# A transformer block with two small expert layers on eight cores: weighing the experts' hidden values instead of their outputs, and a new order of all queues

## The chip, the cores and the metric

The kernel runs on all 8 cores of one Trainium2 chip. Each core works on one of eight sequences of 1024 tokens with 128 features, alone; nothing is exchanged between cores. The metric is the device time of the slowest core in microseconds (us). A core has TensorE (PE, matmuls, results in PSUM banks), VectorE (DVE), ScalarE (ACT), GpSimd (POOL) and SyncE (SP, which here only issues DMAs). Each engine runs its own queue strictly in order and waits on semaphores.

## The reference, cut to what matters

```python
def ffn(x):                        # x: tokens x 128, 8 experts
    scores = x @ gate_w + gate_b
    comb = the two best scores of each token, 0 elsewhere   # n x 8
    h = maximum(einsum('nd,edh->neh', x, w1) + b1, 0)
    eo = einsum('neh,ehd->ned', h, w2) + b2
    return einsum('ne,ned->nd', comb, eo)

def attention(x):                  # RWKV-like
    x_sh = x shifted by one token
    k, v = (x*tm + x_sh*(1-tm)) @ W.T;  r = sigmoid(...) @ Wr.T
    a, b = e1*a + e2*v_t, e1*b + e2     # a scan over the tokens
    return ((a / b) * r) @ Wo.T + bo

x = x + 0.5 * ffn(layernorm(x))
x = x + attention(layernorm(x))
x = x + 0.5 * ffn(layernorm(x))
```

## The kernel before, in words

A core's 1024 tokens are four **units** of 256 tokens (two tiles of 128). A unit passes through FFN 0, attention and FFN 1. The eight experts are four **pairs**, so there are 32 pair steps, j = 16 f + 4 u + p for layer f, unit u and pair p.

The work is cut into named steps (`up.17`, `relu.17`, `down.17`, `norm_ffn1.1`), and one long string, `ORDER`, lists them all. `walk` goes through that string once for each engine and issues the step's instructions that this engine has. So the string sets the order of every queue, and semaphores do the rest.

The steps of a pair in an FFN: `up` (TensorE, L821 to L825): y is split into a rounded and a rest part, and so is w1, so that each expert takes three fast matmuls of 256 columns, six for a pair, into one of two Z banks. `relu` (ScalarE, L465) adds b1 and writes H. `down` (TensorE, L854): H times w2, four float32 matmuls for a pair, which are eight passes, into one of two O banks. Then each expert's output has to be weighed by the token's own `comb` value, which lies on the partitions there. This is `sum`, in three forms: the 20 pairs of `ACT_PAIRS` are weighed by ScalarE into S (L483, four instructions for a pair), the 6 of `VEC_PAIRS` by VectorE into S (L665), and GpSimd adds each of them up in two steps, `fold` (L404) and `join` (L413). The other six pairs are weighed and summed by VectorE (L685).

Around it: `stat`, `mom` (VectorE), `rstd` (GpSimd) and `norm` (VectorE, L565) are the layer normalization; `yT` a transpose on TensorE, `hi` (ScalarE) and `lo` (VectorE) the split of y. The choice of experts runs `score` (TensorE), `sc`, `best`, `pick` (L607), `rest`, `comb` (L623), `combH` (L632), `combL` (L640), all VectorE; `combT` and `bias` (L836) bring comb times b2, and `xb` (L648) adds it to x. Attention of a unit is `y2T`, `y2`, `diff` (L695), `mix_k`, `mix_v`, `mix_r` (L701), `k`, `v`, `r` (TensorE), `dec` (ScalarE), `ev`, two scans, two reciprocals, `wkv` (L708), `wkvr` (L747), `o` and `x2`.

TensorE warms up with 9 matmuls of an identity (L777) while the loads run. One bank of PSUM each is Z0, Z1, O0, O1, TR, SM, KR and V.

## Time and profile before

| | us |
|---|---|
| device time, median of 3 runs | 100.15 (98.89 to 101.15) |
| the profiled execution, span of its slowest core (6) | 97.8 |
| spans of its eight cores | 95.3 to 97.8 |
| VectorE busy | 78.7 |
| ScalarE busy | 62.6 |
| GpSimd busy | 55.4 |
| TensorE busy | 81.5 |

Busy time is the time in which an engine executes at least one instruction; TensorE's matmuls are pipelined, so its figure holds much overlap and says little on how many more it could take. The number of its passes and the distance between their starts say more. The span runs from a core's first instruction to its last; the device time has a little more around it.

### The profile page before, as it was taken

Reading aid. Unit: us, or ns where it says so; the run is one execution under the profiler, and the core shown is the slowest. Engines: PE = TensorE matmul, PEld = TensorE weight load, DVE = VectorE, ACT = ScalarE, POOL = GpSimd, SP = SyncE. Lnnn points to the kernel's source line nnn. Section 1 sums busy time; section 2 is a strip of 40 time slices with the busy share of each in tenths; the row PEclk is TensorE's granted clock in tenths of the full one; section 3 lists DMA queues with packets and bytes.
Section 4 is the critical chain, followed back from the end, with each engine's and each line's share of the span. In section 5 each row is a group of like instructions: output and inputs, shape, how many; then the busy total and the mean of one; then the engine's idle time right before and its main releaser. Section 6 shows DMA issues by size and latency. Waiting matters only on the chain.

```text
span 97.8 us, 2017 instructions; the slowest of 8 cores (95.3 to 97.8 us)
## 1 busy us (share of the span) xinstructions
PE 81.5 (83%) x580; PEld 75.4 (77%) x580; DVE 78.7 (80%) x276; ACT 62.6 (64%) x191; POOL 55.4 (57%) x93
## 2 busy tenths in 40 slices
PE   3950899993999989797999898898949997988960
PEld 3930899892899979696798797797929995987940
DVE  0335684599757999999999999999999889575981
ACT  6003257674238849977799879788939934991510
POOL 5210343566535742996199986996373957399200
PEclk9998557999859999999999999999999999999999
DMA  2999300000000000000000000000001000010201
GB/s 51 62 240 343 108 0 0 3 7 0 0 0 0 3 0 0 7 3 0 0 0 3 0 0 7 0 0 0 0 0 57 7 0 0 0 57 0 60 0 54
DMA packets 2987, 2.62 MB, mean 27 GB/s; under 512 B 240, under 2 KB 2464, under 8 KB 2976
## 3 DMA queue, kind: packets, MB, share of 16 engines
q1 hardware_dynamic: 2560, 2.28, 9.2%
q10 hardware_dynamic: 416, 0.21, 1.3%
q8 instruction: 5, 0.08, 0.4%
q14 instruction: 6, 0.05, 0.2%
HBM read 1.96 MB, written 0.52 MB: 25 GB/s over the span
## 4 chain that ended last, share of the span: by engine, by line
DVE 31%; PE 13%; issue 6%; POOL 2%; DVEq 0%; POOLq 0%
PE O L854 6%; DVE Y_ffn L565 4%; DVE rcp L730 3%; DVE B_ L722 2%; DVE OUT L685 2%; DVE mixed_k L701 2%; DVE mixed_r L701 2%; DVE X L754 2%; DVE A_ L722 2%; POOL rstd_ffn L395 1%; DVE st_ffn L548 1%; PE Z L821 1%; DVE diff L695 1%; DVE picks L607 1%; DVE rest L615 1%
## 5 line engine op out<-in xcount | busy, mean ns | idle before, releaser
L854 PE MATMUL O<-w_f,H 128*128 128x128 f32 x252 | 34.6, 283 | 0.0
L854 PEld LDWEIGHTS O<-w_f,H 128*128 128x128 f32 x252 | 31.9, 197 | 0.6 <-ACT H L465 0.2
L465 ACT ACTIVATE H<-Z,pack 128x256 f32<-128x256 f32 x64 | 26.6, 487 | 8.6 <-PE Z L825 8.6
L404 POOL TENSOR_TENSOR fold_pair<-S 128x256 f32<-128x256 f32 x26 | 19.9, 765 | 12.8 <-ACT S L483 10.3
L821 PE MATMUL Z<-y_hi,w_hi 128*128 128x256 f32 x64 | 22.6, 353 | 3.7 <-ACT y_hi L447 3.7
L483 ACT ACTIVATE S<-O,comb 128x128 f32<-128x128 f32 x80 | 22.7, 373 | 1.7 <-PE O L854 1.4
L825 PE MATMUL Z<-y_lo,w_hi 128*128 128x256 f32 x64 | 19.1, 299 | 0.0
L822 PE MATMUL Z<-y_hi,w_lo 128*128 128x256 f32 x64 | 19.1, 298 | 0.0
L821 PEld LDWEIGHTS Z<-y_hi,w_hi 128*128 128x128 f32 x64 | 13.1, 205 | 4.4 <-ACT y_hi L447 4.0
L822 PEld LDWEIGHTS Z<-y_hi,w_lo 128*128 128x128 f32 x64 | 13.3, 208 | 0.2
L825 PEld LDWEIGHTS Z<-y_lo,w_hi 128*128 128x128 f32 x64 | 13.1, 205 | 0.0
L413 POOL TENSOR_TENSOR joined<-fold_pair,joined 128x256 f32<-128x256 f32 x13 | 10.3, 792 | 0.9
L393 POOL TENSOR_SCALAR var_eps_ffn<-mv_ffn 128x2 f32<-128x2 f32 x8 | 2.2, 281 | 14.8 <-DVE mv_ffn L557 14.7
L565 DVE TENSOR_SCALAR Y_ffn<-X,mv_ffn,rstd_ffn 128x128 f32<-128x128 f32 x16 | 8.3, 557 | 0.3 <-POOL rstd_ffn L395 0.3
L730 DVE RECIPROCAL rcp<-B_ 128x128 f32<-128x128 f32 x8 | 7.3, 925 | 0.0
L548 DVE BATCH_NORM_STATS2 st_ffn<-X 128x6 f32<-128x128 f32 x16 | 3.8, 280 | 3.6 <-DMA X<-x 3.6
L395 POOL TENSOR_TENSOR rstd_ffn<-var_eps_ffn,minus_half 128x2 f32<-128x2 f32 x8 | 5.8, 730 | 0.7
L447 ACT ACTIVATE y_hi<-TR 128x256 fp32r<-128x256 f32 x8 | 3.1, 384 | 4.8 <-PE TR L784 4.8
L648 DVE TENSOR_TENSOR XB<-SM,X 128x256 f32<-128x256 f32 x8 | 3.3, 409 | 3.4 <-PE SM L836 3.4
L437 ACT ACTIVATE w_hi<-w_f 128x256 fp32r<-128x256 f32 x4 | 1.6, 412 | 6.5 <-DMA w_f<-w 6.5
L784 PE MATMUL TR<-ident,Y_ffn 128*128 128x128 f32 x16 | 3.6, 310 | 2.5 <-DVE Y_ffn L565 2.5
L777 PE MATMUL O<-ident 128*128 128x128 f32 x18 | 4.2, 430 | 1.6 <-POOL ident L383 1.6
(99 smaller groups left out, 149.7 us busy)
## 6 DMA issues: line engine op xcount, KB each, us to landing
w_f<-w SPq DMA_DIRECT2D x2, 256.0 KB, 6.8
w_f<-w SPq DMA_DIRECT2D x1, 512.0 KB, 8.6
X<-x SPq DMA_DIRECT2D x3, 128.0 KB, 6.6
out<-OUT SPq DMA_DIRECT2D x3, 128.0 KB, 1.8
att_T<-att_w SPq DMA_DIRECT2D x1, 256.0 KB, 6.6
X<-x ACTq DMA_DIRECT2D x1, 128.0 KB, 7.2
out<-OUT SPq DMA_DIRECT2D x2, 64.0 KB, 1.6
pack<-packed ACTq DMA_DIRECT2D x1, 78.5 KB, 3.6
```

What stands on the lines that cost most here:

```text
L395: nc.gpsimd.tensor_tensor(rstd[k][:, n], var_eps[k][:, n], minus_half[:], ALU.pow).then_inc(rstd_made[k], 1)
L404: nc.gpsimd.tensor_tensor(fold_pair[:, n % S_RING].rearrange("p c d -> p (c d)"), S[:, n % S_RING, 0], S[:, n % S_RING, 1], ALU.add).then_ ...
L413: nc.gpsimd.tensor_tensor(sum_after(j)[0], fold_pair[:, n % S_RING], base, ALU.add).then_inc(pair_joined, 1)
L465: last = nc.scalar.activation(H[:, j % H_RING, toks(k)], Z[j % Z_RING][:, toks(k)], ACT.Relu, bias=b1_col[:, e:e + 1])
L483: last = nc.scalar.activation(S[:, n % S_RING, k, c * P:(c + 1) * P], O[j % O_RING][:, at:at + P], ACT.Copy, scale=comb[f][:, t, e:e + 1])
L548: last = nc.vector.bn_stats(st[k][:, n], LN[k][:, n])
L565: last = nc.vector.tensor_scalar(Y[k][:, n], LN[k][:, n], mv[k][:, n, 0:1], rstd[k][:, n:n + 1], ALU.subtract, ALU.mult)
L730: nc.vector.reciprocal(rcp[:, n], B_[:, n]).then_inc(rcp_made, 1)
L821: nc.tensor.matmul(z, w1_hi[:, e], y_hi[f][:, toks(u)], start=True, stop=False)
L822: nc.tensor.matmul(z, w1_lo[:, e], y_hi[f][:, toks(u)], start=False, stop=False)
L825: last = nc.tensor.matmul(z, w1_hi[:, e], y_lo[f][:, toks(u)], start=False, stop=True)
L854: last = nc.tensor.matmul(o_bank(j, c, k)[:, at:at + P], H[:, j % H_RING, at:at + P], w2_f[:, PAIR * p + k], start=True, stop=True)
```

## The change

The kernel is written anew in these points, and `ORDER` is another string throughout.

1. Units are of two styles. In `late` units (FFN 0 unit 0, FFN 1 unit 3) outputs are weighed behind `down`, now all by VectorE's `sum`. In the six `early` units the hidden values H are weighed ahead of `down`, and TensorE adds all eight experts and the bias up in one O bank. One addition `res` on VectorE then takes the place of all sums.
2. For this, a token's weight must stand on every partition. `comb` is transposed (`cT`), copied by ScalarE (`cC`), written by an SP DMA to DRAM (`cbW`, 8 rows of 1 KB) and read back by SP DMAs (`cbR`, one for each pair) that broadcast 2 KB to all 128 partitions, 256 KB into CB.
3. In an early unit pairs 0 and 1 are *straight*: VectorE's `vw` takes max(z, -b1) times the weight straight out of the Z bank, with no relu; the term b1 times w2 that is left out is added to b2 by a matmul, `bcor`. Pairs 2 and 3 go through ScalarE's relu, and GpSimd's `pw` multiplies their 512 columns by the weights in place.
4. The choice of experts replaces everything but the two best by 0 in one step (L653), so `pick`, `rest`, `combH` and `combL` are gone. The experts stand in reverse order in the inputs.
5. All 24 tiles are normalized by ScalarE, from a shift that GpSimd makes; `diff` and `wkv` run on GpSimd.
6. Three Z banks; `k` and `v` share one bank AT. `bias` and `cT` run as float32 matmuls by tile. w1 comes in three loads in place of two, and five more identity matmuls stand behind the first transpose.

```diff
-Z_RING = 2
-H_RING = 8
+Z_RING = 3
+H_RING = 16
+CB_RING = 3
+KEEP_WARM = 5
+STYLE = (('late', 'early', 'early', 'early'), ('early', 'early', 'early', 'late'))
+STRAIGHT = ((2, 2, 2, 2), (2, 2, 2, 2))
...
+            def write_weights(f):
+                def step(u):
+                    sp.wait_ge(combT_made[f], nth(f"cC{f}", u))
+                    sp.dma_start(weights_dram[f * UNITS + u], combT[f][:, u]).then_inc(weights_out[f][u], 16)
+            def broadcast_weights(j):
+                sp.wait_ge(weights_out[f][u], 16)
+                if n >= CB_RING:
+                    sp.wait_ge(*hidden_done(i))
+                sp.dma_start(CB[:, n % CB_RING, PAIR * p:PAIR * (p + 1)].rearrange("p e t -> p (e t)"),
+                             rows.unsqueeze(0).to_broadcast([P, PAIR * UNIT])).then_inc(cb_in[n % CB_RING][p], 16)
...
-                nc.gpsimd.tensor_tensor(fold_pair[:, n % S_RING].rearrange("p c d -> p (c d)"), S[:, n % S_RING, 0], S[:, n % S_RING, 1],
-                                        ALU.add).then_inc(pair_folded, 1)
...
+            def weigh(j):
+                pool.wait_ge(relu_made, nth("relu", j))
+                pool.wait_ge(*cb_landed(j))
+                nc.gpsimd.tensor_tensor(hidden, hidden, CB[:, cb_slot(f, u), PAIR * p:PAIR * (p + 1)].rearrange("p e t -> p (e t)"),
+                                        ALU.mult).then_inc(pool_weighed, 1)
...
+            def weigh_straight(j):
+                dve.wait_ge(z_full, nth("up", j))
+                dve.wait_ge(*cb_landed(j))
+                for k in range(PAIR):
+                    last = nc.vector.scalar_tensor_tensor(out=h_slot(j)[:, toks(k)], in0=z_bank(j)[:, toks(k)], scalar=neg_b1[:, e:e + 1],
+                                                          in1=CB[:, cb_slot(f, u), e], op0=ALU.max, op1=ALU.mult)
+                last.then_inc(straight_made, 1)
...
+            def add_ffn(f, src, dst):
+                    dve.wait_ge(down_done, max(nth("down", j) for j in pairs))
+                    nc.vector.tensor_tensor(flat(dst[:, here(u)]), o_bank(f"bias{f}", u)[:, 0:UNIT], flat(src[:, here(u)]),
+                                            ALU.add).then_inc(res_made[f], 1)
...
 def down(j):
+                if early(f, u):
+                    into = o_bank(f"bias{f}", u)
+                    for c in range(TILES):
+                        for k in range(PAIR):
+                            last = nc.tensor.matmul(into[:, c * P:(c + 1) * P], h_slot(j)[:, k * UNIT + c * P:k * UNIT + (c + 1) * P],
+                                                    w2_f[:, PAIR * p + k], start=False, stop=final and k == PAIR - 1, skip_group_check=True)
```

A piece of the new string around the first early unit (unit 1 of FFN 0), with other words left out: `cC0.1 yT0.3 sum.3 up.5 cbW0.1 ... rsum.0 ... score0.2 ... up.11 ... cbR.4 ... bcor.0 ... up.4 b2v.0 cT0.2 bias0.1 vw.4 ... y2T.0 ... bias0.2 pw.6 down.4 vw.5 score0.3 pw.7 up.8`.

VectorE before, where the experts of unit 1 of FFN 0 are chosen (`best` are the eight scores in order, `comb` the weights that are left):

```order
L587 SCALAR_TENSOR_TENSOR sc_part<-SM,half_bias 128x16
L590 SCALAR_TENSOR_TENSOR sc<-SM,sc_part 128x2x8
L565 TENSOR_SCALAR Y_ffn<-X,mv_ffn,rstd_ffn 128x128 x2
L599 MAX best<-sc 128x8 x2
L607 COPY picks<-best 128x2x2
L615 MATCH_REPLACE rest<-picks,sc 128x14 x2
L537 TENSOR_TENSOR u_minus_w<-pack 128x1
L538 TENSOR_TENSOR w_minus_u<-pack 128x1
L539 TENSOR_SCALAR neg_2w<-pack 128x1
L632 TENSOR_TENSOR comb_split<-sc,rest 128x2x16
L623 TENSOR_TENSOR comb<-sc,rest 128x16
L640 TENSOR_TENSOR comb_split<-comb,comb_split 128x16
```

VectorE after, where the experts of units 2 and 3 of FFN 0 are chosen (Z is what `up` left in PSUM, CB the broadcast weights):

```order
L630 SCALAR_TENSOR_TENSOR sc_part<-SM,half_bias 128x16
L633 SCALAR_TENSOR_TENSOR sc<-SM,sc_part 128x2x8
L641 MAX best<-sc 128x8 x2
L653 MATCH_REPLACE comb<-best,sc 128x10 x2
L580 TENSOR_TENSOR b_v<-SM,b_f 8x128
L678 SCALAR_TENSOR_TENSOR H<-Z,neg_b,CB 128x256 x4
L630 SCALAR_TENSOR_TENSOR sc_part<-SM,half_bias 128x16
L633 SCALAR_TENSOR_TENSOR sc<-SM,sc_part 128x2x8
```

The choice now ends with L653, and the two straight pairs of unit 1 stand between two choices; a normalization stands in VectorE's queue no more.

TensorE before, behind the last `up` of unit 1 of FFN 0 (`w_f,H` is a down step, `comb_split` the transpose of comb, `b_split` the bias):

```order
L854 MATMUL O<-w_f,H 128x128 x4
L807 MATMUL SM<-ident,comb_split 48x128
L854 MATMUL O<-w_f,H 128x128 x4
L836 MATMUL SM<-b_split,combT 128x256
L784 MATMUL TR<-ident,Y_ffn 128x128 x2
```

TensorE after, behind `up.4`, where the first early unit's outputs begin (L824 is the transpose of comb, L866 the bias of an early unit, L885 its down step):

```order
L824 MATMUL SM<-ident,comb 8x128 x2
L866 MATMUL O<-b_v,combT 128x128 x2
L800 MATMUL TR<-ident,Y_L 128x128 x2
L866 MATMUL O<-b_v,combT 128x128 x2
L885 MATMUL O<-w_f,H 128x128 x4
L814 MATMUL SM<-gate_pair,y_hi 128x16
L815 MATMUL SM<-gate_pair,y_lo 128x8
```

Down steps of an early unit follow the bias in the same bank; the first of them waits for `vw.4`, and the next unit's scores stand behind it.

## Rows read from the trace of the kernel before

**Rows 1.** The page, part 1: busy us of each engine, share, instructions.

```profile
PE 81.5 (83%) x580; PEld 75.4 (77%) x580; DVE 78.7 (80%) x276; ACT 62.6 (64%) x191; POOL 55.4 (57%) x93
```

**Rows 2.** The page, part 2: VectorE's busy tenths in 40 slices.

```profile
DVE  0335684599757999999999999999999889575981
```

**Rows 3.** The middle stretch: length; PE, PEld, DVE, ACT, POOL busy; PEclk, DMA share, GB/s.

```profile
24.40:73.00 48.60, 43.94 (x320) 40.34 (x321) 46.00 (x152) 37.85 (x118) 33.24 (x48) 0.96 0.00 1
```

**Rows 4.** The chain that ended last, in order of time: start us, us, what.

```profile
85.23 0.18 DVE sc_part L587
...
88.38 0.29 PE SM L807
88.67 0.94 PE O L854 x8
89.61 0.31 PE SM L836
...
90.36 0.12 PE Z L825
```

**Rows 5.** Groups of VectorE: count | busy us, mean ns | idle before.

```profile
L565 DVE TENSOR_SCALAR Y_ffn<-X,mv_ffn,rstd_ffn 128x128 f32<-128x128 f32 x16 | 8.3, 557 | 0.3 <-POOL rstd_ffn L395 0.3
L665 DVE TENSOR_TENSOR S<-O,comb 128x512 f32<-128x512 f32 x6 | 4.1, 678 | 0.1
L565 DVE TENSOR_SCALAR Y_ln<-X,mv_ln,rstd_ln 128x128 f32<-128x128 f32 x8 | 4.0, 535 | 0.0
L607 DVE COPY picks<-best 128x4 f32<-128x4 f32 x8 | 3.7, 460 | 0.1
L648 DVE TENSOR_TENSOR XB<-SM,X 128x256 f32<-128x256 f32 x8 | 3.3, 409 | 3.4 <-PE SM L836 3.4
L695 DVE TENSOR_TENSOR diff<-yT 128x256 f32<-128x256 f32 x4 | 2.6, 648 | 0.0
L640 DVE TENSOR_TENSOR comb_split<-comb,comb_split 128x16 fp32r<-128x16 f32 x8 | 2.3, 290 | 0.3
L708 DVE TENSOR_TENSOR wkv<-A_,rcp 128x256 f32<-128x256 f32 x4 | 2.1, 536 | 0.1
L623 DVE TENSOR_TENSOR comb<-sc,rest 128x16 f32<-128x16 f32 x8 | 2.0, 254 | 0.0
```

**Rows 6.** Groups: the nearest to the new operations, and what ScalarE and GpSimd lose.

```profile
L483 ACT ACTIVATE S<-O,comb 128x128 f32<-128x128 f32 x80 | 22.7, 373 | 1.7 <-PE O L854 1.4
L404 POOL TENSOR_TENSOR fold_pair<-S 128x256 f32<-128x256 f32 x26 | 19.9, 765 | 12.8 <-ACT S L483 10.3 <-DVE S L665 2.4
L685 DVE SCALAR_TENSOR_TENSOR OUT<-O,comb,OUT 128x128 f32<-128x128 f32 x12 | 3.5, 344 | 0.6 <-PE O L854 0.5
L747 DVE SCALAR_TENSOR_TENSOR wkvr<-KR,r_half_sum,wkv 128x256 f32<-128x256 f32 x4 | 1.9, 480 | 0.1
```

**Rows 7.** TensorE's timeline: start us, us, what, [idle before <- releaser].

```profile
10.17 0.58 PE L821 MATMUL Z<-y_hi,w_hi 128*128 128x256 f32 x1 [3.72 <-ACT y_hi L447]
24.41 0.29 PE L807 MATMUL SM<-ident,comb_split 128*48 128x128 f32 x1 [1.56 <-DVE comb_split L640]
```

**Rows 8.** The page, part 6: DMA issues, KB each, median us to landing.

```profile
w_f<-w SPq DMA_DIRECT2D x2, 256.0 KB, 6.8
out<-OUT SPq DMA_DIRECT2D x3, 128.0 KB, 1.8
```

**Rows 9.** Spans and mean granted TensorE clock of two cores.

```profile
core 0: 95.6 us, clock 1.000
core 6: 97.8 us, clock 0.948
```

**Rows 10.** Timelines of GpSimd and VectorE around 18.5 us.

```profile
18.26 0.74 POOL L404 TENSOR_TENSOR fold_pair<-S 128x256 f32<-128x256 f32 x1 [2.73 <-ACT S L483]
19.08 0.73 POOL L413 TENSOR_TENSOR joined<-fold_pair,XB 128x256 f32<-128x256 f32 x1
...
18.45 1.44 DVE L565 TENSOR_SCALAR Y_ffn<-X,mv_ffn,rstd_ffn 128x128 f32<-128x128 f32 x2
```

More of the change, by code:

```diff
@@ L46 @@
-x1b.0 dec.0 relu.10 scanB.0 rstd_ln.1 v.0 up.11 down.10 ev.0 combH0.3 tanh.0 norm_ln.1 combL0.3 combT0.3 fold.8
-join.8 sum.9 y2T.1 fold.9 scanA.0 relu.11 rcp0.0 up.12 join.9 down.11 sum.10 r.0 rcp1.0 fold.10 up.13 y2.1 relu.12
-join.10 diff.1 sum.11 wkv.0 wkvr.0 o.0 combC0.3 mix_k.1 mix_r.1 k.1 x2.0 mix_v.1 bias0.3 stat_ffn1.0 relu.13 fold.11
-down.12 join.11 tanh.1 stat_ln.2 mom_ffn1.0 xb0.3 mom_ln.2 dec.1 sum.12 rstd_ffn1.0 v.1 up.14 up.15 relu.14 ev.1
-rstd_ln.2 scanB.1 norm_ffn1.0 fold.12 down.13 rcp0.1 norm_ln.2 x1b.1 relu.15 yT1.0 hi1.0 lo1.0 join.12 sum.13
@@ L66 @@
+pw.26 relu.28 down.25 sc1.3 best1.3 down.24 comb1.3 pw.27 down.26 up.29 up.30 relu.29 down.27 relu.30 cT1.3 down.28
+res1.2 cC1.3 store.2 bias1.3 down.29 xb1.3 sum.28 up.31 sum.29 down.30 relu.31 sum.30 down.31 sum.31 store.3
 """
@@ L91, in nth, with early @@
-    def nth(bank, step, unit):
-        return bank_uses[bank].index((step, unit)) + 1
     def split(j):
         return j // (UNITS * PAIRS), j // PAIRS % UNITS, j % PAIRS
-    LAST = 2 * UNITS * PAIRS - 1
-    def on_pool(j):
-        return j in ACT_PAIRS or j in VEC_PAIRS
-    def place(j, pairs):
-        return sum(i < j for i in pairs)
-    def pool_pairs(j):
-        return place(j, ACT_PAIRS) + place(j, VEC_PAIRS)
-    def vec_steps(j):
-        first = j - j % (UNITS * PAIRS)
-        return PAIR * TILES * sum(not on_pool(i) for i in range(first, j))
+    def early(f, u):
+        return STYLE[f][u] == "early"
@@ new lines, in straight, with nth, nth_of, halves_inverted @@
+    def straight(j):
+        f, u, p = split(j)
+        return early(f, u) and p < STRAIGHT[f][u]
+    def nth(name, i):
+        return [n for s, n in order if s == name].index(i) + 1
+    def nth_of(names, name, i):
+        return [s for s in order if s[0] in names].index((name, i)) + 1
+    def halves_inverted(u):
+        return max(nth_of(("rcp0", "rcp1"), f"rcp{k}", u) for k in range(TILES))
+    EMPTIES = {
+        "TR": {"yT0": "lo0", "yT1": "lo1", "y2T": "y2", "o": "x2"},
+        "SM": {"score0": "sc0", "score1": "sc1", "cT0": "cC0", "cT1": "cC1", "bcor": "b2v", "bias0": "xb0", "bias1": "xb1"},
+        "AT": {"rsum": "rsumC", "kv": "wkvr"},
+    }
@@ new lines, in fills @@
+    def fills(bank_name, step, unit):
+        if step in ("bias0", "bias1") and early(int(step[-1]), unit):
+            return False
+        return step in EMPTIES[bank_name]
+    bank_uses = {b: [s for s in order if fills(b, *s)] for b in EMPTIES}
+    z_uses = [j for s, j in order if s == "up"]
+    o_uses = [(s, i) for s, i in order if s in ("bias0", "bias1") and early(int(s[-1]), i) or s == "down" and not early(*split(i)[:2])]
+    cb_uses = [(int(s[-1]), i) for s, i in order if s in ("cbW0", "cbW1")]
@@ new lines, in sums, with o_emptied, ffn_made @@
+        def sums(j):
+            f = split(j)[0]
+            mine = [i for s, i in order if s == "sum" and split(i)[0] == f]
+            return PAIR * TILES * mine.index(j)
+        def o_emptied(step, i):
+            if step == "down":
+                return sum_step[split(i)[0]], sums(i) + PAIR * TILES
+            f = int(step[-1])
+            return res_made[f], nth(f"res{f}", i)
+        def ffn_made(f, u):
+            if early(f, u):
+                return res_made[f], nth(f"res{f}", u)
+            return sum_step[f], sums((f * UNITS + u + 1) * PAIRS - 1) + PAIR * TILES
@@ L678, in weigh_and_sum @@
-                last_of = {c: 0 if p == 0 or on_pool(j - 1) else at - TILES + c + 1 for c in range(TILES)}
+                dst, made, at = (X1, OUT)[f], sum_step[f], sums(j)
+                by_tile = f == 1 and p == PAIRS - 1
+                dve.wait_ge(down_done, nth("down", j))
+                if p == 0:
+                    dve.wait_ge(comb_made[f], nth(f"comb{f}", u))
+                    dve.wait_ge(xb_made[f], nth(f"xb{f}", u))
+                steps = [(k, c) for c in range(TILES) for k in range(PAIR)] if by_tile else [(k, c) for k in range(PAIR) for c in range(TILES)]
@@ L785, in step @@
                     last.then_inc(tr_full, 1)
+                    if name == "yT0" and u == 0:
+                        for _ in range(KEEP_WARM):
+                            nc.tensor.matmul(O[0][:, 0:P], ident[:], ident[:], start=True, stop=True)
                 return step
```

695 lines of the change are left out of this document (336 added, 359 removed).

## The prediction

> **What bounds the kernel now.** First the busy shares of the page [rows 1]: VectorE 80%, TensorE 83%, ScalarE 64%, GpSimd 57%. No engine stands out, so the mean has to be taken apart. VectorE's slices [rows 2] show why: it is mostly at 3 to 8 tenths in the first thirteen slices of 2.45 us, at 9 and more in each of the next eighteen, and lower again behind them. The middle stretch says the same in microseconds [rows 3]: from 24.4 to 73.0 us VectorE is busy for 46.00 of 48.60 us, and TensorE runs 320 passes. A pass through TensorE at full clock costs 0.12 us, which the chain shows both for a pass of w1 and for the eight passes of one pair's down step (0.94 us, so 0.12 each) [rows 4]. So TensorE has 320 x 0.12 = 38.4 us of real work in those 48.6 us and is kept waiting for about 10 of them. The chain's last part, from 85 us on, is VectorE's selection of the two best experts (85.23 to 88.38 us) and then TensorE's down and up steps. Hence three stages: a front to 24.4 us (loads, a slow clock, short chains), a middle bound by VectorE, and a tail bound by TensorE and one selection chain.
>
> The profiled execution's span is 97.8 us, the median of the runs 100.15 us; 2.35 us lie around the span, and I keep them.
>
> **What VectorE loses and gains.** Gone from its queue, each with its busy time [rows 5]: all 24 normalizations (8.3 + 4.0), eight `picks` copies (3.7), the weighing of six pairs into S (4.1), the small subtractions around `comb` (2.3 and 2.0, and eight more of the latter's kind, 2.0), `diff` (2.6) and `wkv` (2.1), and six of eight `XB` additions (6 x 0.41 = 2.5). Sum 33.6 us. New on it: `vw`, 12 pairs of two instructions that read 256 columns of PSUM and a weight from SBUF. The trace has no such row; the lower bound is an addition of that width (0.41, the `XB` row), the upper is twice the 128-wide sum (0.69); I take the nearest, `wkvr` with the same form and width at 0.48, so 24 x 0.48 = 11.5 us. Six `res` additions at 0.41 make 2.5. Two units keep the old way and are now summed on VectorE throughout, 32 sums against 24, 8 x 0.344 = 2.8 [rows 6]. Small preparations 0.4. Sum 17.2 us. VectorE goes from 78.7 to about 62.3 us. The order rows show it locally: from a score to `comb` stand two kinds of work where six stood, and the new `H` rows come in.
>
> **What the other engines get.** ScalarE loses 80 weighings (22.7) and 24 of 64 relus, and gains 24 normalizations, which with the weighing's 0.373 for the same shape are 9.0 us; relus of twice that width cost no less each, so these two cancel at least. It ends near 40 us and has room [rows 1, 6]. GpSimd loses 26 folds (19.9) and the 26 joins of like length (about 20). It gains 12 multiplications of 512 columns; a fold of 256 takes 0.765, so one takes between 0.77 and 1.53, and I take 1.45, since fold time is mostly per column: 17.4 us. With four `diff` and four `wkv` (6) and 24 tiny shifts (6) it ends near 45 us [rows 6].
>
> TensorE gets more work. Bias: 16 matmuls of two passes for 8 single ones of 0.31 (32 x 0.12 - 8 x 0.31 = 1.4 us); the transposes of `comb`, 16 for 8 (1.0); `bcor`, 4 matmuls of two passes (1.0) [rows 4]. That is +3.4 us; the five KEEP_WARM matmuls lie in the 3.72 us in which TensorE waits for the first y_hi and cost nothing [rows 7] (they would cost 1.2 us if y_lo came at once).
>
> **The new wait.** A straight pair now waits for a weight that goes ScalarE, SP queue, DRAM, SP queue, SBUF. Behind `vw.4` on VectorE stand `vw.5`, the scores of unit 3 and the mixes of attention; for `vw.4` waits TensorE's `down.4`, and behind that `score0.3` and `up.8`. Z banks add to this: `up.8` takes the bank that `vw.5` empties. The trace prices the write by the nearest stores, 128 KB in 1.8 us; a broadcast of 256 KB lies between that and the 6.8 us that a weight load of 256 KB took in the crowded front [rows 8]. The queues are empty when the broadcasts run (a DMA share of 0.00 in the middle stretch [rows 3]), so I take 2.2 us, near the lower end. With 0.45 us for an issue the first weight is there 1.8 + 0.45 + 2.2 = 4.4 us after the copy `cC0.1`. TensorE's cover between `cC0.1` and `down.4` is 3 ups of 6 passes, a score of 4, bcor 8, two bias steps of 4, and three pairs of transposes: 44 passes, 5.3 us. So it is hidden, with 0.9 us to spare; without that cover the whole 4.4 us would be seen. Later units have more work between.
>
> The Trainium skill, "DMA: Bandwidth & Descriptors", section "Anatomy of one DMA", puts a transfer at a fixed 2.0 us plus bytes over 436 GB/s; by that figure, an estimate, the write and the broadcast would take 2.0 + 2.6 us, or 5.0 with the issue, still under the cover. Such a DMA is in no row of this trace.
>
> **The sum, stage by stage.** Front: VectorE's selection chain made TensorE wait 1.56 us at 24.41 [rows 7]; it is shorter by picks, comb_split and comb. But unit 0's sums all fall to VectorE. I take -1.0. Middle: VectorE's share of the 16.4 us is 46.0/78.7, 9.6, so it needs about 36.5 us; TensorE needs 38.4 plus two thirds of 3.4, 40.7. TensorE becomes the tighter one, and the two are so close that neither will be filled: VectorE was filled to 95% where the next engine was 8 us behind, here the next is 4 behind, and I take 92%, 40.7/0.92 = 44.2, so -4.4. Tail: the last selection chain (3.15 us from 85.23 to 88.38) falls to some 1.1, but TensorE has the rest of its extra work and a sum by tile at the end; I take -0.6. Together -6.0: 97.8 - 6.0 = 91.8 us of span, and 94.2 us with what lies around it.
>
> **The rivals.**
> Better filled. If TensorE's in-order queue fits the others' as well as VectorE's did (95% of 40.7, so 42.8), the front loses the slow clock too (core 0 at clock 1.000 took 95.6, core 6 at 0.948 took 97.8 [rows 9]), 91.8 - 1.4 - 2.2 = 88.2, time 90.5. Against it: five extra matmuls cover only one gap of TensorE.
>
> Blocked by GpSimd's long operation. A normalization of two tiles that starts at 18.45 takes 1.44 us, while GpSimd runs from 18.26 to 19.00 and, with the join behind it, to about 19.8 [rows 10]; its row's mean is 0.557. VectorE was made to wait for whole GpSimd operations. The changed kernel has twelve operations twice as long, and 20 of VectorE's (12 mixes, 8 scans) have two operands in SBUF. If each waited for half of one, 20 x 0.73 = 14.5, VectorE would be back at 77, and the span at 96 to 97: time about 98.5. For it: those rows. Against it: GpSimd holds such operations in 27 of some 90 us, not always.
> The Trainium skill, "SBUF — State Buffer", section "SBUF: two separate sides", says that the port pair VectorE and GpSimd share is an exclusive lock for the whole instruction, for VectorE's 2-port modes and its instructions with two SBUF inputs. By that rule, the trace agrees (1.44 us), this rival is the cost of the change.
>
> Weights late (the slower side). Eight cores read the same few KB of DRAM 128 times over. It decides from a write and a read of more than 5.3 us together. At 6.8 us for the read the first early unit waits 1.8 + 0.45 + 6.8 - 5.3 = 3.8 us, six units at 1.7 to 3.8 make some 10, time 104.
>
> Waits in TensorE's order. Straight pairs hold a Z bank until VectorE, in order, gets to them, where a relu on a half idle ScalarE freed it. Twelve such pairs at 0.5 us (one VectorE instruction ahead) take back the 6 us: time about 100, no gain at all. For it: VectorE, though lighter, is still busy for two thirds.
>
> **How the numbers follow.** Forecast 0.58; better filled 0.12; blocked 0.10; late weights 0.10; waits in the order 0.10. Predicted 94.2 us. The range runs from 89.5 (the better case with a little to spare) to 101.5, which holds the blocked case and the waits, and leaves out the late weights and the edges, under 2 in 10. About 2% is what can be told from no change here, 98.1 to 102.2 us. Faster: 0.58 + 0.12 and half of what the blocked case holds, 0.75. Within 2%: 0.12. Slower: 0.13, the late weights and a part of the waits.
>
> **What would show it.** VectorE busy near 63 us and its eighteen nines in a row broken; GpSimd's `H` rows at 1.4 to 1.5 us; CB landing in 2 to 3 us, and no idle time of VectorE put down to CB; TensorE's 630 or so passes closer together, 73 passes or more per 10 us in the middle; ScalarE near 40 us. Mixes and scans above 0.9 us would show the lock; idle of `O<-w_f,H` behind `H` of VectorE would show the waits in the order. The prediction is wrong if the middle stays at 48 us.

## The result, and the profile after

The changed kernel took 108.12 us (median of 4 runs, 106.79 to 109.27); the kernel before took 99.69 us beside it. The ratio is 1.083, with a 95% interval of 1.0752 to 1.0908: slower by 8%, where 94.2 us, a ratio of about 0.94, was forecast. The profiled execution's span is 105.8 us against 97.8. Here and below a median is over all runs, while ratios and intervals leave out the slow ones, in which mostly the four cores of one die ran over 1% longer than the other four at a lower clock.

The page of the changed kernel, part 1 (busy us of each engine, which answers to [rows 1]), three lines of its part 2 (40 slices of 2.65 us: busy tenths, clock in tenths, GB/s of the DMA), its chain that ended last by engine and line, and the groups that wait for a broadcast:

```profile
PE 88.9 (84%) x630; PEld 81.2 (77%) x630; DVE 65.0 (61%) x240; ACT 43.7 (41%) x110; POOL 44.1 (42%) x86
...
PE   3956899999979947999968893499999999799960
...
PEclk9999999999999995579999999556999999999996
...
GB/s 77 98 201 327 23 0 0 3 9 94 305 22 245 137 51 294 55 3 0 0 0 6 0 6 84 310 2 0 3 156 284 12 57 336 56 6 8 42 0 50
...
PE 33%; DMA 20%; DVE 14%; POOL 14%; issue 11%; ACT 3%; SPq 2%; DVEq 0%; POOLq 0%
DMA CB<-weights_dram 10%; PE O L885 8%; DMA X<-x 6%; PE O L892 5%; PE Z L847 4%; DMA weights_dram<-combT 4%; DVE X L697 3%; PE Z L848 3%; PE Z L851 3%; POOL rstd L445 2%; POOL shift_L L449 2%; POOL H L458 2%; SPq L409 2%; DVE H L678 1%; POOL rstd_L L445 1%
...
L458 POOL TENSOR_TENSOR H<-H,CB 128x512 f32<-128x512 f32 x12 | 15.3, 1286 | 11.2 <-DMA CB<-weights_dram 9.5
...
L678 DVE SCALAR_TENSOR_TENSOR H<-Z,neg_b,CB 128x256 f32<-128x256 f32 x24 | 10.4, 474 | 7.7 <-DMA CB<-weights_dram 4.8
```

The engine sums came out as forecast: VectorE 65.0 us (62.3), ScalarE 43.7 (40), GpSimd 44.1 (45), 630 passes on TensorE. What each engine has to do was forecast rightly, and what the program makes of it was not. The chain holds two kinds of DMA that did not exist before, with 14% of the span; TensorE has holes at 38 and at 64 to 68 us; and behind each of them the clock falls (slices 16 to 18 and 26 to 28).

The changed kernel's chain where the second early unit waits (start us, us, what), its timeline of SP there, and the time from issue to landing of all 24 broadcasts:

```profile
26.76 2.79 DMA weights_dram<-combT
30.88 6.78 DMA CB<-weights_dram
37.74 0.88 DVE H L678 x2
```

```profile
26.76 0.28 SPq L397 DMA_DIRECT2D weights_dram<-combT  x1
29.57 1.74 SPq L409 DMA_DIRECT2D CB<-weights_dram  x4
```

```profile
DMA to landing us min/median/max: 3.3/4.2/6.8
```

From the write's issue at 26.76 to the weight at 37.66 us lie 10.9 us: 2.79 for a write of 8 KB, 1.3 until SP has issued three broadcasts and comes to the one that the chain runs through (30.88), and 6.78 for that one to land. It is `cbR.8`, which `vw.8` waits for first of all and which the new string issues last of the four (`cbR.9`, `cbR.11`, `cbR.10`, `cbR.8`). Another order of the four was not tried.

The forecast of 4.4 us under a cover of 5.3 was made for the first early unit. There the trip was late by little (SP, then VectorE, then TensorE):

```profile
21.26 0.30 SPq L397 DMA_DIRECT2D weights_dram<-combT  x1
22.67 2.46 SPq L409 DMA_DIRECT2D CB<-weights_dram  x4
```

```profile
27.19 0.88 DVE L678 SCALAR_TENSOR_TENSOR H<-Z,neg_b,CB 128x256 f32<-128x256 f32 x2 [1.60 <-DMA CB<-weights_dram]
```

```profile
28.21 1.13 PE L885 MATMUL O<-w_f,H 128*128 128x128 f32 x8 [0.24 <-DVE H L678]
```

From the write's issue to the first weighing are 5.9 us here; VectorE waited 1.60 us for the weight, and TensorE 0.24 before `down.4` and 0.79 before `up.8` (on core 4 these last were 2.01). On the eight cores this stretch took 4.9 to 5.9 us in the first early unit and 7.0 to 11.0 in the second.

The middle stretch of the changed kernel, which answers to [rows 3], and two parts of it (length; PE, PEld, DVE, ACT, POOL busy; PEclk, DMA share, GB/s):

```profile
24.40:73.00 48.60, 40.60 (x264) 36.51 (x262) 33.20 (x104) 19.62 (x50) 26.93 (x41) 0.86 0.28 88
```

```profile
38.50:47.00 8.50, 7.64 (x38) 7.23 (x39) 6.09 (x16) 1.27 (x3) 4.80 (x7) 0.60 0.43 123
60.00:76.00 16.00, 12.68 (x76) 11.36 (x76) 13.33 (x46) 7.82 (x21) 8.87 (x16) 0.79 0.22 67
```

TensorE gets 264 passes done where it got 320 before. Behind the late weight it runs at a granted clock of 0.60, 38 passes in 8.5 us. The wait thus costs twice: once while TensorE stands still, and once while it runs at the lower of its two levels, 1.2 in place of 2.4 GHz. Of the eight cores only this one and core 4 fall to the low clock between 28 and 52 us, and they are the two slowest: 105.8 and 104.9 us, the others 99.7 to 102.8.

### The profile page after: what moved, and what is told of

Same layout as the page of the kernel before. It is cut to its first block, busy times and chain, and to the rows that moved or that the text cites. A ratio compares the mean times of both kernels' runs of the same rounds, so it can differ in the third digit from the quotient of the medians.

```text
span 105.8 us, 2008 instructions; the slowest of 8 cores (99.7 to 105.8 us)
## 1 busy us (share of the span) xinstructions
PE 88.9 (84%) x630; PEld 81.2 (77%) x630; DVE 65.0 (61%) x240; ACT 43.7 (41%) x110; POOL 44.1 (42%) x86
## 4 chain that ended last, share of the span: by engine, by line
PE 33%; DMA 20%; DVE 14%; POOL 14%; issue 11%; ACT 3%; SPq 2%; DVEq 0%; POOLq 0%
DMA CB<-weights_dram 10%; PE O L885 8%; DMA X<-x 6%; PE O L892 5%; PE Z L847 4%; DMA weights_dram<-combT 4%; DVE X L697 3%; PE Z L848 3%; PE Z L851 3%; POOL rstd L445 2%; POOL shift_L L449 2%; POOL H L458 2%; SPq L409 2%; DVE H L678 1%; POOL rstd_L L445 1%
## 5 line engine op out<-in xcount | busy, mean ns | idle before, releaser
L885 PE MATMUL O<-w_f,H 128*128 128x128 f32 x192 | 26.7, 293 | 0.8 <-DVE H L678 0.8
L885 PEld LDWEIGHTS O<-w_f,H 128*128 128x128 f32 x192 | 25.4, 209 | 1.8 <-issue 1.2
L523 ACT ACTIVATE H<-Z,pack 128x256 f32<-128x256 f32 x40 | 16.4, 470 | 20.9 <-PE Z L851 20.9
L847 PE MATMUL Z<-y_hi,w_hi 128*128 128x256 f32 x64 | 20.7, 324 | 2.3 <-DVE H L678 2.1
L458 POOL TENSOR_TENSOR H<-H,CB 128x512 f32<-128x512 f32 x12 | 15.3, 1286 | 11.2 <-DMA CB<-weights_dram 9.5
L678 DVE SCALAR_TENSOR_TENSOR H<-Z,neg_b,CB 128x256 f32<-128x256 f32 x24 | 10.4, 474 | 7.7 <-DMA CB<-weights_dram 4.8
L501 ACT ACTIVATE Y<-X,shift,rstd 128x128 f32<-128x128 f32 x16 | 7.0, 487 | 9.6 <-POOL shift L449 9.6
L591 DVE BATCH_NORM_STATS2 st<-X 128x6 f32<-128x128 f32 x16 | 3.8, 283 | 5.8 <-DMA X<-x 5.8
L800 PE MATMUL TR<-ident,Y 128*128 128x128 f32 x16 | 3.3, 289 | 4.3 <-ACT yT L528 2.5
L464 POOL TENSOR_TENSOR X1B<-X,pack 128x256 f32<-128x256 f32 x4 | 2.7, 681 | 10.0 <-DVE X L697 6.0
L445 POOL TENSOR_TENSOR rstd<-var_eps,minus_half 128x2 f32<-128x2 f32 x8 | 6.2, 773 | 0.7
L814 PE MATMUL SM<-gate_pair,y_hi 128*128 128x16 f32 x16 | 4.1, 268 | 2.5 <-DVE y_lo L618 2.5
```

The source lines that it names most:

```text
L445: nc.gpsimd.tensor_tensor(rstd[k][:, here(u)], var_eps[k][:, here(u)], minus_half[:], ALU.pow).then_inc(rstd_made[k], 1)
L458: nc.gpsimd.tensor_tensor(hidden, hidden, CB[:, cb_slot(f, u), PAIR * p:PAIR * (p + 1)].rearrange("p e t -> p (e t)"), ALU.mult).then_inc( ...
L501: last = nc.scalar.activation(Y[k][:, n], LN[k][:, n], ACT.Identity, bias=shift[k][:, n:n + 1], scale=rstd[k][:, n:n + 1])
L523: last = nc.scalar.activation(h_slot(j)[:, toks(k)], z_bank(j)[:, toks(k)], ACT.Relu, bias=b1_col[:, e:e + 1])
L678: last = nc.vector.scalar_tensor_tensor(out=h_slot(j)[:, toks(k)], in0=z_bank(j)[:, toks(k)], scalar=neg_b1[:, e:e + 1], in1=CB[:, cb_slot ...
L800: last = nc.tensor.transpose(TR[:, c * P:(c + 1) * P], Y[k][:, n], ident[:])
```

## The experiments

Each ratio is to the kernel before, run on the same chip.

### Is it the weights, and which part of them?

**e1_const** weighs by a constant, with no write and no broadcast; **e2_unwaited** moves the same data, but nobody on VectorE or GpSimd waits for it (only SP waits for the earlier broadcast into the same place). Both weigh by wrong numbers.

```diff
-pool.wait_ge(*cb_landed(j))
+pool.wait_ge(const_set, 1)
-... in1=CB[:, cb_slot(f, u), e], op0=ALU.max, op1=ALU.mult)
+... in1=CONST[:, toks(k)], op0=ALU.max, op1=ALU.mult)
-walk({"cbW0": ..., "cbW1": ..., "cbR": ..., "store": store})   # e1 only
+walk({"store": store})                                          # e1 only
```

> The changed kernel without the trip of the weights through DRAM: no write of the transposed weights, no broadcast, and the 24 weighing steps of VectorE and 12 of GpSimd take a constant from SBUF (so six units are weighed wrongly; every instruction of the engines stays). Theory late weights: the engines' work was forecast well and only the wait for the broadcasts is to blame, so the time falls from 108 to about 94 (90 to 97). Rival order: the new order's own waits between the engines and TensorE's clock cost the 8%, and the time stays at 104 or more. In between, both have a share.

> All write and broadcast DMAs of the changed kernel run as before, but nobody waits for them: the weighing steps take a constant from SBUF (six units weighed wrongly). Theory late weights: the loss is the wait, so this is within 1 us of the run without any DMA. Rival traffic: 6.3 MB of broadcasts slow the engines themselves, and this stays at least 4 us above that run.

e1: 103.15 us, ratio 1.0332 (1.0195 to 1.0469). e2: 102.96 us, ratio 1.0302 (1.0196 to 1.0407). So the broadcasts' traffic costs nothing that can be told, and the wait for them costs 5.0 parts in a hundred (by the two intervals 3.4 to 6.6), or 5 us, low clock behind it included. e1 lies between its two theories, and e2 is where the first had it. The other thing shown is that without any weights to wait for the kernel is still 3% slower than before. So more than half of the miss of 13.9 us is not the weights.

**e3_nowrite** reads every broadcast from one 2 KB row of the input w1 and leaves out the write; **e4_distinct** reads 128 different rows of w1 instead of one row 128 times. Both weigh by wrong numbers too.

```diff
-rows = weights_dram[f * UNITS + u, PAIR * p:PAIR * (p + 1)].rearrange("e t -> (e t)")
+rows = w1[0, 0:4].rearrange("e t -> (e t)")          # e3
+rows = w1[:, 0:4].rearrange("p e t -> p (e t)")      # e4, without to_broadcast
```

> The 24 broadcasts stay and are waited for, but they read two experts' worth of an input in place of the written weights, as soon as the transposed weights stand in SBUF (six units weighed wrongly): the write to DRAM and the wait for it are gone. Each of the six writes took 1.4 to 2.8 us to land. Theory late weights: the write is a third of the trip, so the time falls by 3 to 5 us against the changed kernel. If a broadcast behind a write is slowed by it, more. Rival order: no change.

> Write and broadcasts as in the changed kernel, but each of the 24 reads brings 128 different rows of 2 KB of an input instead of one row 128 times (six units weighed wrongly): same bytes, same waits. Theory hot rows: reading one row 128 times is what takes 4.2 us, so landing falls to 2.5 us and the time by 5 us or more. Theory plain size: 256 KB four times in a row on eight cores takes that anyway, landing stays at 3.5 to 4.5 us and the time within 1.5 us of the changed kernel.

Both missed. e3 took 144.8 us (141.85 to 147.04), e4 111.62 us, ratio 1.1169 (1.1057 to 1.1282). The time from issue to landing, first of e3, then of e4, and e3's DMA share and GB/s in 40 slices:

```profile
DMA to landing us min/median/max: 5.6/13.7/18.8
```

```profile
DMA to landing us min/median/max: 2.9/4.7/7.8
```

```profile
DMA  3590004779887898920001899619999999920101
GB/s 87 85 355 12 0 7 52 80 75 89 79 81 78 82 84 66 85 41 0 0 5 11 82 83 52 68 9 57 49 57 71 122 65 62 120 55 0 41 0 37
```

e4 says that reading one row 128 times is not what makes the changed kernel's broadcasts slow, since distinct rows land no sooner. e3 says that the source matters all the same: the same bytes from one row for all 24 broadcasts move at about 80 GB/s per core with the DMA engines 8 to 9 tenths busy, where the changed kernel's slices with a broadcast reach 300. What sets the two sources apart (one row for all units against a fresh one for each, an input against a scratch buffer) was not tried. e3 therefore doesn't price the write.

### The hole at 60 us

e1 leaves a hole on TensorE. Its waits in e1's timelines of TensorE and ScalarE, and e1's window behind it:

```profile
61.34 0.41 PE L802 MATMUL TR<-ident,Y 128*128 128x128 f32 x2 [1.82 <-ACT yT L530]
63.24 0.38 PE L816 MATMUL SM<-gate_pair,y_hi 128*128 128x16 f32 x1 [1.49 <-DVE y_lo L620]
```

```profile
60.05 0.88 ACT L503 ACTIVATE Y<-X,shift,rstd 128x128 f32<-128x128 f32 x2 [1.46 <-POOL shift L452]
```

```profile
60.00:70.00 10.00, 7.17 (x31) 0.66 0.00 0
```

ScalarE waits 1.46 us for GpSimd's `shift` before norm1.1 (L503), and the short y2.3 (L530), which empties the bank that TensorE wants, is queued behind it. Then TensorE does 31 passes in 10 us. All eight cores of e1 have a low clock in this window, 0.66 to 0.83. **g1_fill** puts 22 identity matmuls ahead of the three tiles that TensorE waits for; **g2_y2first** only swaps the order on ScalarE.

```diff
+FILL = {("yT1", 0): 5, ("yT1", 1): 9, ("score1", 1): 8}     # g1
+for _ in range(FILL.get((name, u), 0)):                     # g1
+    nc.tensor.matmul(SM[:, UNIT:UNIT + P], ident[:], ident[:], start=True, stop=True)
-norm1.0 y2T.2 down.13 y2.2   ...   y2T.3 scanA.2 norm1.1 rcp0.2 cbR.18 y2.3   # g2
+y2T.2 down.13 y2.2 norm1.0   ...   y2T.3 y2.3 scanA.2 norm1.1 rcp0.2 cbR.18   # g2
```

> The version with constant weights and no broadcasts (six units weighed wrongly; 103.15 us) plus 22 matmuls of an identity into unused columns, at the places where TensorE waits: ahead of yT1.0 (5), yT1.1 (9) and score1.1 (8). In that version TensorE stands still from 59.5 to 63.2 us and then runs at half clock until about 70 us. Theory clock: the half clock is the cost of the hole, so with work in it the clock stays at 1.0 there and the time falls by 2.5 to 3.5 us. Rival: the hole alone counts (something else is late next), so the time stays within 1 us, or grows by the fillers.

> The version with constant weights and no broadcasts (six units weighed wrongly; 103.15 us) with two steps of the order changed: ScalarE's y2.2 and y2.3 stand ahead of norm1.0 and norm1.1, which wait for GpSimd's shift. Theory: in ScalarE's queue y2.3 waits behind norm1.1 and so do diff, the mixes and TensorE's yT1.1 (which waits for the bank that y2.3 empties); with the swap diff and mixes come 2 us earlier, yT1.1 about 0.3 us earlier, and the time falls by 0.5 to 2 us. Rival: the place of y2 counts nothing, since norm1.1 itself is late (GpSimd's chain of five small operations); then no change.

g1: 101.75 us, ratio 1.0177 (1.0069 to 1.0286), less than was expected. g2: 101.31 us, ratio 1.0129 (1.004 to 1.0218), as expected. Against e1's 1.0332 that is 1.5 and 2 parts in a hundred. g1's interval overlaps e1's (1.0195 to 1.0469) widely enough that its gain is likely but not shown; g2's is just clear of noise. g1's window on its slowest core (5; e1's is core 0):

```profile
60.00:70.00 10.00, 9.97 (x84) 1.00 0.01 2
```

Of the 44 passes that compute nothing 34 bridge these holes (the other ten run at 50 us), 30 of them inside the window. The clock stays at 1.00, on all eight cores, and TensorE does 54 passes of its own there; e1's core 0 did 31 and its core 5 did 45.

**h2_mended** makes both edits in the changed kernel itself.

> The changed kernel whole, with the two small mends: y2.2 and y2.3 ahead of norm1.0 and norm1.1 in ScalarE's queue, and 22 matmuls of an identity where TensorE waits for yT1.0, yT1.1 and score1.1. Apart, without broadcasts, they gave 1.8 and 1.4 us. Theory: holes and clock are a part of the loss of their own, beside the late weights, so the time falls by 2 to 4 us, to 104 to 106. Rival: the late weights set the time whatever TensorE does between; within 1 us of the changed kernel.

107.6 us, ratio 1.074 (1.0659 to 1.0822): half a microsecond by the medians, not told from nothing, where 2 to 4 were expected. As long as the weights come late, mending the hole brings next to nothing.

### What is left: passes, or chains?

**i1_ceiling** is e1 with both edits; **j1_passes** is the kernel before with 48 passes more; **l1_fewer** is g2 with 48 passes less.

```diff
+if c == 0 and p < 3:                                        # j1, in down
+    nc.tensor.matmul(O[j % O_RING][:, 0:P], H[:, j % H_RING, 0:P], w2_f[:, PAIR * p], start=True, stop=True)
+if not early(f, u):                                         # l1, in up
     nc.tensor.matmul(z, w1_lo[:, e], y_hi[f][:, toks(u)], start=False, stop=False)
```

> The changed kernel with constant weights (no write, no broadcast; so its output is not the reference's) and with both mends of the hole at 60 us: y2 ahead of norm1 on ScalarE, and 22 identity matmuls ahead of the three tiles that TensorE waits for. Theory of a TensorE that is full: late weights, the hole and the low clock are all gone and still it takes 99 to 101 us, since the added passes have their price in full. Theory of the prediction (10 us to spare on TensorE in the middle): 94 to 96 us.

> The kernel before plus 24 small matmuls (48 passes, 48 x 0.12 = 5.8 us), each a repeat of down's first matmul, so that nothing but TensorE's work grows. Theory of the prediction (TensorE has 10 us to spare in the middle): plus 0 to 3 us. Theory of a TensorE that is full: plus 4 to 6 us.

> g2_y2first (the changed kernel with constant weights and y2 ahead of norm1; 101.31 us, ratio 1.0129) with 48 passes less on TensorE: the w1_lo term of up is left out in the six units of the early style, so the output is less exact too. Theory that TensorE is full once the change has unloaded VectorE: the 48 passes come off in full, 48 x 0.12 = 5.8 us, so 95 to 97 us, ratio 0.95 to 0.97. Theory of the prediction (10 us to spare on TensorE in the middle, something else sets the pace): 0 to 2 us less, 99.3 to 101.3.

i1: 101.01 us, ratio 1.0066 (1.0013 to 1.0119). j1: 101.63 us, ratio 1.017 (1.0104 to 1.0236). l1: 97.8 us, ratio 0.9807 (0.9745 to 0.9869). So a pass is worth 0.017 x 99.7/48 = 0.035 us in the kernel before and (1.0129 - 0.9807) x 99.7/48 = 0.067 us in the changed one, where it takes 0.12. j1 came out as the prediction's theory had it (0 to 3 us), i1 at the upper edge of the other theory, and l1 between the two. The kernel before takes in seven tenths of an added pass, the changed one a little under half of it: TensorE has probably moved nearer to being the bound, but isn't it over the whole kernel. The two prices come from different passes in different places, and their intervals just overlap (0.022 to 0.049 and 0.044 to 0.089). i1, with 379 passes in 49 us, says little on its own, since 44 of them are fillers; together the two mends gain 2.7 parts in a hundred over e1, clear of noise, but i1 can't be told from g2. The window rows of g2, the second for the tail, then from 73 us to the end for g2 and for the kernel before (PE busy, clock, DMA):

```profile
24.00:73.00 49.00, 44.92 (x332) 40.70 (x331) 39.63 (x127) 24.29 (x62) 29.68 (x48) 0.97 0.00 1
70.00:90.00 20.00, 19.99 (x168) 19.20 (x167) 10.63 (x39) 7.72 (x19) 7.28 (x10) 1.00 0.05 15
```

```profile
73.00:99.20 26.20, 22.61 (x184) 0.97 0.07 21
```

```profile
73.00:97.80 24.80, 20.22 (x159) 1.00 0.08 23
```

In the tail TensorE does a pass each 0.119 us and is the bound. From 73 us on g2 has 184 passes left where the kernel before has 159, and 25 x 0.119 = 3.0 us, an estimate, is what they cost there. In the middle it does 332 in 49.0 us, 68 in 10 us, hardly more than the 66 of before [rows 3], though VectorE has only 39.6 us of work there. What keeps the middle slow was not settled.

### The parts of the change, one by one

**b1_choice**: the kernel before with the one-step choice of experts (no picks, rest and split of comb; the bias from f32 by tile). **b2_actnorm**: before with all normalizations on ScalarE. **b4_pool**: b1 with diff and wkv on GpSimd.

```diff
-nc.vector.tensor_copy(picks[f][:, n, 0:TOP_K], best[f][:, n, 0:TOP_K])                       # b1
-last = nc.vector.match_replace(rest[f][:, c], picks[f][:, c], sc[f][:, c], 0.0)
+last = nc.vector.match_replace(comb[f][:, c], best[f][:, c, TOP_K:TOP_K + MAX8], sc[f][:, c], 0.0)
-last = nc.vector.tensor_scalar(Y[k][:, n], LN[k][:, n], mv[k][:, n, 0:1], rstd[k][:, n:n + 1], ...)   # b2
+last = nc.gpsimd.tensor_scalar(shift[k][:, t:t + 1], mv[k][:, t, 0:1], rstd[k][:, t:t + 1], -1.0, ...)
+last = nc.scalar.activation(Y[k][:, n], LN[k][:, n], ACT.Identity, bias=shift[k][:, n:n + 1], scale=rstd[k][:, n:n + 1])
-nc.vector.tensor_tensor(wkv[:, toks(u)], A_[:, toks(u)], rcp[:, toks(u)], ALU.mult)          # b4
+nc.gpsimd.tensor_tensor(wkv[:, toks(u)], A_[:, toks(u)], rcp[:, toks(u)], ALU.mult)
```

> The kernel before with one part of the change alone: comb is made in one step (experts reversed), its split into high and low parts is gone, and comb's transpose and the bias are float32 matmuls by tile. VectorE loses 3.7 + 1.7 + 2.3 + 0.2 us of work and waits less; TensorE gains 24 passes, about 3 us. Theory of the prediction (middle stage bound by VectorE): 3 to 5 us faster than before. Rival (TensorE was nearly as tight as VectorE, as its 9.3 us of gaps in 48.6 say): the passes take back half, 0 to 2.5 us faster.

> The kernel before with another part alone: all 24 normalizations on ScalarE, from a shift that GpSimd makes; order unchanged. VectorE loses 12.3 us of 78.7, ScalarE gains 9 to 11, GpSimd 6. Theory of the prediction: VectorE is relieved where it bounds, 3 to 6 us faster. Rival (found in the changed kernel): the way over GpSimd's shift and ScalarE's queue makes each norm 1 to 2 us later, and TensorE waits for it; then within 2 us of before, or slower.

> The kernel before with the one-step choice of experts (97.25 us) and with diff and wkv on GpSimd as in the changed kernel. VectorE loses 4.7 us more, GpSimd gains 5. Theory relief: 1 to 2 us faster than 97.25. Rival queue: diff and wkv stand behind folds and joins in GpSimd's queue, attention's chain gets longer, and it is slower than 97.25.

b1: 97.25 us, ratio 0.9713 (0.9641 to 0.9785), with VectorE at 73.4 us and 32 passes more: faster than both kernels. From 24 to 73 us it does 349 passes, with VectorE busy for 46.8 us of the 49. b2: 103.89 us, ratio 1.0338 (1.0253 to 1.0422), though VectorE falls to 70.1. b4: 100.73 us, ratio 1.0053 (1.0009 to 1.0096), so 3.4 parts in a hundred above b1. The waits that took the place of VectorE's work, in b2 and in b4 (engine, line waited for: us in total, times, longest):

```profile
PEld TR L789 <- ACT Y_ffn L454: 6.1, 4, 3.3
...
PE TR L789 <- ACT Y_ffn L454: 5.0, 3, 3.0
```

```profile
DVE wkvr L702 <- POOL wkv L430: 5.9, 4, 2.2
```

Two of the three moves that lighten VectorE cost time. A normalization now goes from VectorE to GpSimd, through one more tiny step there, to ScalarE, and each stands in a queue behind longer work; `wkv` left VectorE in the middle of a chain that comes back to VectorE. Both runs price the move in the kernel before: in its order, which was made for the old places, and in b4 behind the 26 folds and joins that GpSimd has there and not in the changed kernel. An order made anew for the moved steps was not tried.

Then the normalizations back on VectorE, in the changed kernel (**h1_dvenorm**, NORM_ON_ACT = []) and in e1 (**h3_const_dvenorm**):

> The changed kernel whole, but with all 24 normalizations back on VectorE (GpSimd makes no shift). Alone in the kernel before, moving them to ScalarE cost 3.4%. Theory norm chain: the same here, so the time falls from 108 to 104 to 106. Rival lock: GpSimd's operations of 512 columns are 1.27 us long and a normalization on VectorE waits for them whole; then it is 2 us or more slower than the changed kernel.

> The version with constant weights and no broadcasts (six units weighed wrongly; 103.15 us) with all 24 normalizations on VectorE. If the norm chain over GpSimd and ScalarE is what is left of the loss, the time falls by 3 us or more, to or below the kernel before. Rival lock: VectorE's normalizations wait for GpSimd's 1.27 us operations, and it is not faster.

h1: 108.28 us (105.63 to 110.48) for the changed kernel's 108.12 (106.79 to 109.27): nothing can be told, and neither theory is borne out. h3: 109.84 us (108.35 to 112.12) where e1 took 103.15 (102.31 to 103.44). Neither h1 nor h3 has an interval, but h3's range lies well above e1's, by 4.9 us at least. So moving the normalizations off VectorE is a loss of 3.4 parts in a hundred in the kernel before and a gain of some 5 us in the changed one without its broadcasts. Timelines of h3 (VectorE, then GpSimd) show one thing that stands against VectorE:

```profile
43.63 1.53 DVE L612 TENSOR_SCALAR Y_L<-X,mv_L,rstd_L 128x128 f32<-128x128 f32 x2
```

```profile
43.69 1.39 POOL L461 TENSOR_TENSOR H<-H,CONST 128x512 f32<-128x512 f32 x1 [0.91 <-ACT H L525]
```

Two normalizations take 1.53 us, and they end when GpSimd's 512-column multiplication does (45.16 and 45.08 us). The group of these eight has a mean of 0.688 us where it had 0.535 before [rows 5], and one of them took 1.30 us. But the other sixteen have 0.383 where they had 0.557, so that all 24 take 10.7 us of VectorE in h3 and took 12.3 before: longer instructions alone don't make the 5 us. VectorE as a whole is busy for 74.2 us in h3 and for 64.9 in e1.

### The best version, and the clock in its front

**k1_choice_warm** is b1 with the change's five identity matmuls behind the first transpose; **m1_warmer** has 14, and **b1_again** is b1 beside it.

```diff
+if name == "yT0" and u == 0:
+    for _ in range(KEEP_WARM):      # 5 in k1, 14 in m1
+        nc.tensor.matmul(O[0][:, 0:P], ident[:], ident[:], start=True, stop=True)
```

> b1_choice (the one-step choice alone, the best version so far, 97.25 us) plus five identity matmuls behind TensorE's first transpose. In b1 seven of eight cores show about half clock for some 7 us from 8 us on. Theory that this low clock costs time at the front: 1 to 2 us faster than 97.25. Rival: nothing, since the front there waits for loads and ScalarE and not for TensorE.

> b1_choice once more, on the same chip as m1_warmer, as its measure: 96.5 to 98 us, ratio 0.96 to 0.975.

> b1_choice with 14 identity matmuls (28 passes, some 3.4 us) behind TensorE's first transpose in place of k1's five. In k1 they end 2.1 us before the first matmul of up on core 4, and its clock is at half from 11 to 17 us; on core 0, where up came earlier and the hole was 0.82 us, the clock stays full and the span is 4.4 us shorter. Theory that this hole brings the low clock and the low clock costs the time: full clock in the front on nearly all cores and 1.5 to 3 us less than b1_again, ratio 0.93 to 0.955. Rival: the time is that of b1_again within 0.5 us, since VectorE sets the pace whatever TensorE's clock is.

k1: 97.58 us, ratio 0.962 (0.9534 to 0.9707), which overlaps b1's: no gain shown. In the profiled executions seven cores of b1 have a low clock between 8 and 24 us, three of k1, and none of m1. k1's timelines of TensorE (core 0, core 4, then core 7), the clock of core 7 there, and the spans of cores 0 and 4:

```profile
8.68 0.39 PE L780 MATMUL Z<-y_hi,w_hi 128*128 128x256 f32 x1 [0.82 <-ACT y_hi L440]
```

```profile
10.23 0.38 PE L780 MATMUL Z<-y_hi,w_hi 128*128 128x256 f32 x1 [2.10 <-ACT y_hi L440]
```

```profile
10.38 0.38 PE L780 MATMUL Z<-y_hi,w_hi 128*128 128x256 f32 x1 [2.60 <-ACT y_hi L440]
```

```profile
8.00:24.00 16.00, 13.33 (x108) 1.00 0.17 60
```

```profile
core 0: 91.3 us, clock 1.000
...
core 4: 95.7 us, clock 0.964
```

On core 4, where y_hi stands behind a copy of weights that land late, TensorE idles for 2.10 us and runs at half clock until about 17 us; on core 0 it idles for 0.82 and stays at full clock. But core 7 idles for 2.60 us and stays at full clock too, and core 6 idles for 0.45, then for 0.87, and falls. So the length of one wait doesn't say whether the clock falls. m1 bridges the hole, and the low clock is gone from the front of all eight cores. Its page's clock slices, on its slowest core:

```profile
PEclk9999999999999999995569999999999999999996
```

The time went from 97.41 (96.75 to 98.33) to 96.74 us (94.74 to 97.48), less than expected by the medians, 2 us by the fastest runs, and without an interval to go by: on this core a low clock turned up at 43 to 50 us instead; what opened the hole there was not followed up. b1_again had a ratio of 0.9765 (0.9714 to 0.9816), so b1's gain of 2 to 3% stands on two chips. m1 is the best version by its median, 0.97 of before, but b1 is the one whose gain is shown.

## Why the prediction was wrong, point by point

**Engine sums: right.** VectorE 65.0 for 62.3, `vw` at 474 ns for the forecast 480, GpSimd's `H` at 1.29 us for 1.45.

**The five KEEP_WARM matmuls at no cost: not contradicted.** All eight cores of the changed kernel have a clock of 1.00 from 8 to 24 us, where four of the kernel before have 0.79 to 0.89. What the matmuls cost was not measured apart.

**"So it is hidden, with 0.9 us to spare": failed.** By little in the first early unit: 5.9 us for 4.4, and 0.24 and 0.79 us of waiting on TensorE. By much in the second, of which the prediction says that later units have more work between: write, issues and read took 10.9 us. The read was taken "near the lower end", at 2.2 us between 1.8 and 6.8 [rows 8]; it took 3.3, 4.2 and 6.8 (lowest, median, highest). The write went to 2.79 us, and SP issues four broadcasts one after another, of which the forecast counted one. The rival of late weights had the right mechanism, at a chance of 0.10 and outside the range. Its sizes were not right: 3.8 us were put on the first unit, where VectorE waited 1.60 us (its longest single wait, 3.2, is the second unit's), and the whole was 10 us where e1 shows 5. The Trainium skill, "DMA: Bandwidth & Descriptors", section "Anatomy of one DMA", gives 2.0 us plus bytes over 436 GB/s for a DMA that GpSimd issues; by that figure, an estimate, 256 KB take 2.6 us. These broadcasts are issued by SP, on eight cores at once, and the fastest of the 24 took 3.3 us, so the measurement decides.

**"TensorE has 320 x 0.12 = 38.4 us of real work ... and is kept waiting for about 10": true, but of less use than taken.** j1 bears it out for the kernel before: of 5.8 us of added passes 1.7 were seen. But this room could not be used as the forecast used it. g2's 332 passes took 49.0 us at a clock of 0.97, though VectorE no longer filled the stage, and taking 48 of them away in the whole kernel gave 3.2 us of 5.8 (l1). That the room lies between links of chains, and not at the end of a queue, fits this and is not shown. The extra work was put at 3.4 us, which is its 40 passes at 0.085, the ten of KEEP_WARM at nothing; at l1's 0.067 us a pass all 50 make 3.3. That the two agree is luck.

**"So it needs about 36.5 us ... I take 92%, 40.7/0.92 = 44.2, so -4.4": failed, and weighs most.** It turned busy time off VectorE into pace. The sign that the prediction named was 73 passes or more per 10 us in the middle; g2, free of late weights and of the hole, does 68. Of the 33.6 us that leave VectorE, 17.0 (normalizations, `diff`, `wkv`) leave as links of a chain, and no price was given for that. In the kernel before, b2 and b4 show a price of 3.4 parts in a hundred for either move, while the normalizations' move is a gain of some 5 us between h3 and e1. So a microsecond of busy time had no worth of its own. Of the parts tried in the kernel before, only the one-step choice, which shortens the chain as well as the queue, gains (b1, -2.9).

**The tail, "-0.6": failed too.** The forecast left it a third of 3.4 us of extra work. From 73 us on g2 takes 26.2 us where the kernel before takes 24.8: it has 25 passes more left there, 3.0 us at 0.119, in the one stage where TensorE is filled. What is left at 73 us also hangs on how far the stages ahead of it got, so this is the smaller part of the miss and not cleanly parted from the step above.

**The account.** 94.2 us forecast is a ratio of 0.941 and 1.083 was measured. Of the 0.142 between them, late weights are 0.050 (e1), the hole behind norm1.1 is 0.020 (g2), and 0.072 is left in a kernel free of both. Of the 0.083 by which the changed kernel is slower than the one before, the first two are 0.070. What the 0.072 is made of stays open. b2 and b4 together would be 0.068, but they may not be added up here: what they show holds in the kernel before, and h3 shows the opposite for the normalizations.

**Blocked by GpSimd's long operation: seen, but not where it was put.** The changed kernel keeps its normalizations off VectorE, and its twelve mixes take 7.2 us where they took 6.9. With the normalizations on it, h3 has some that end with GpSimd's operation; what share of h3's 5 us this is was not separated. By the Trainium skill, "SBUF — State Buffer", section "SBUF: two separate sides", the shared port pair is held for the whole instruction; 1.53 us for two normalizations beside a multiplication of 1.39 us agrees.

**Waits in TensorE's order: small.** The changed kernel's `O<-w_f,H` idles 0.8 us for VectorE's `H`, and `Z<-y_hi,w_hi` 2.1 us, where the weight was late; the 6 us of this rival are not there.

## What to carry to other kernels

Before work is moved off the busiest engine, ask which chain it is a link of, and try the move by itself in the kernel that it is meant for: the same move cost 3.4% in one kernel here and gained 5 us in another. A small value sent through DRAM to all partitions has to be priced with its write, every issue of its queue and the slowest landing, and compared with the cover of each unit, not of the first alone; what is needed first has to be issued first. And where TensorE stands still for a microsecond or two, reckon with the half clock that may follow, and look at what is queued ahead of the short step that it waits for.
